# Cross attention: the low halves of the turned probabilities are taken in front of both heads' masks

### What is the reference?

```python
x = x + jnp.tanh(g_xattn[0]) * _L0_xattn_ref(_layernorm(x, axis=-1), ctx_1024, ctx_1024, mask, Wq, Wk, Wv, Wo, 16)
# inside it:
    scores = jnp.einsum('bhqd,bhkd->bhqk', qh, kh) + attn_mask
    probs = jax.nn.softmax(scores, axis=-1)
    ctx = jnp.einsum('bhqk,bhkd->bhqd', probs, vh)
```

### What was edited?

VectorE's list for a step is reordered: the subtraction of pair g-2 now stands ahead of the masks of both heads of pair g, where it stood between them. No instruction is added or taken away, and the lists of the other engines stay as they are.

```diff
                 if 0 <= g - 3:
                     heads_low(g - 3)
-                if g < STEPS:
-                    add_mask(g, 0)
                 if 0 <= g - 2 < STEPS:
                     turned_low(g - 2)
                 if g < STEPS:
+                    add_mask(g, 0)
                     add_mask(g, 1)
```

### What did one profiled run look like?

How to read it: one execution, slowest core, us unless ns; L and a number is a source line. 1 busy time by engine, 2 the same in 40 slices (tenths; PEclk the granted TensorE clock), 3 DMA queues, 4 the chain that set the end, 5 groups by cost and what they waited for, 6 DMA issues and landing times. The chain is left out here.

```text
span 3009.9 us, 59825 instructions
## 1 busy us (share of the span) xinstructions
PE 2838.4 (94%) x23360; PEld 1972.7 (66%) x23360; DVE 2446.3 (81%) x4170; ACT 1568.8 (52%) x3741; POOL 1249.8 (42%) x1411
## 2 busy tenths in 40 slices
PE   6999999998799999999999999998899999999997
PEld 4777777776355555555555555554788888888886
DVE  6888888886788888888888888886887888878875
ACT  5777777776344444544444444444343343433432
POOL 2444443443355555555555555555022222222212
PEclk9999999999899999999999999999999999999999
DMA  3111111110010110110100001005988787897881
GB/s 106 38 47 54 35 53 48 38 52 21 31 33 31 34 33 27 34 35 31 34 31 25 29 31 34 31 22 147 230 186 189 185 197 171 200 198 175 199 183 46
DMA packets 94871, 250.20 MB, mean 83 GB/s; under 512 B 10240, under 2 KB 55936, under 8 KB 78208
## 3 DMA queue, kind: packets, MB, share of 16 engines
q1 hardware_dynamic: 94592, 246.39, 32.4%
HBM read 210.70 MB, written 35.65 MB: 82 GB/s over the span
## 5 line engine op out<-in xcount | busy, mean ns | idle before, releaser
L130 PE MATMUL b_shared<-expert_weights,b_srcT 128*128 128x512 f16 (+1 forms) x4032 | 902.4, 375 | 53.7 <-DVE b_mixed L1096 40.3
L130 PEld LDWEIGHTS b_shared<-expert_weights,b_srcT 128*128 128x128 f16 x4032 | 378.3, 98 | 498.3 <-DVE b_mixed L1096 66.6
L130 PE MATMUL c_acc<-output_weights,c_scaled 128*128 128x256 f16 x4096 | 678.9, 273 | 0.0
L130 PE MATMUL c_acc<-expert_weights,c_scaled 128*128 128x256 f16 x2048 | 559.4, 273 | 1.5 <-DVE c_scaled L1631 1.5
L1727 ACT CAST c_scaled<-c_gated 128x1024 f16<-128x1024 f32 x256 | 259.1, 1012 | 504.5 <-DVE c_gated L1624 286.5
L937 POOL TENSOR_TENSOR b_partial<-b_mixed 128x512 f32<-128x512 f32 x256 | 369.2, 1443 | 244.7 <-DVE b_mixed L1096 231.4
L328 POOL TENSOR_SCALAR a_probs<-a_probs,a_inv_sum 128x256 f32<-128x256 f32 x512 | 258.2, 522 | 437.6 <-DVE a_inv_sum L380 437.6
L1235 ACT ACTIVATE b_probs<-b_pair,b_neg_max 128x256 f32<-128x256 f32 x512 | 238.7, 474 | 379.4 <-DVE b_neg_max L1103 379.4
L130 PEld LDWEIGHTS c_acc<-output_weights,c_scaled 128*128 128x128 f16 x4096 | 401.6, 98 | 49.1 <-issue 0.3
L1631 DVE TENSOR_TENSOR c_scaled<-c_gated,c_scaled 128x1024 f16<-128x1024 f32 x256 | 312.3, 1220 | 102.0 <-ACT c_scaled L1727 97.5
L1096 DVE TENSOR_TENSOR b_mixed<-b_shared,b_gate 128x512 f32<-128x512 f32 x512 | 344.1, 681 | 0.8 <-PE b_shared L130 0.8
(11 more groups left out here) (135 smaller groups left out, 4778.6 us busy)
## 6 DMA issues: line engine op xcount, KB each, us to landing
expert_weights<-gateT_scratch SPq DMA_DIRECT2D x256, 512.0 KB, 11.8
headsT_scratch<-b_headsT SPq DMA_DIRECT2D x64, 256.0 KB, 2.4
expert_weights<-headsT_scratch SPq DMA_DIRECT2D x32, 512.0 KB, 12.0
a_raw_next<-in_b_weights SPq DMA_DIRECT2D x16, 656.0 KB, 4.1
b_raw_next<-in_c_wo SPq DMA_DIRECT2D x16, 512.0 KB, 4.2
a_x_in<-in_x SPq DMA_DIRECT2D x16, 256.0 KB, 4.4
a_ctx_raw<-in_ctxT SPq DMA_DIRECT2D x16, 256.0 KB, 4.6
a_mask<-in_mask SPq DMA_DIRECT2D x16, 256.0 KB, 2.7
```

The costliest lines, as they stand in the source:

```text
L130: mm = nc.tensor.matmul(out, lhs(a), rhs(b), start=(first and n == 0), stop=(last and n == len(PASSES) - 1))
```

### How fast was the old version?

| what | us |
|---|---|
| span of the profiled execution | 3009.9 |
| busy in the whole span: TensorE, VectorE, ScalarE, GpSimd | 2838.4, 2446.3, 1568.8, 1249.8 |
| busy between 100 and 700 us of the span (cross attention): the same | 583.05, 491.57, 474.11, 245.29 |
| granted TensorE clock in that stretch | 1.00 |
| waits between 100 and 730 us: ScalarE's exponentials for the masks' row maxima | 112.5 (228 times) |
| the same stretch: TensorE for the low halves of the heads, and of the turned probabilities | 12.1 and 4.8 |

### Faster or slower?

New time over old: 1.0367, so slower.

The changed kernel takes 3124.36 us (median of 4 runs, 3123.01 to 3126.02) against 3014.81 us before: 109.6 us longer, a ratio of 1.0367 with a 95% interval of 1.0354 to 1.0380.

The account below looks back on a forecast made before the run. The prediction took a closed ring through ScalarE and VectorE to bound cross attention: 51.3 us a batch, 7.6 more than 43.7, over sixteen batches about 122 us on top of the time before, giving 3136 us, range 3105 to 3162.

Parts of the forecast that it names:

- the ring: Cross attention: turned copy, subtraction, mask 0, exponential 0, q/k copy, exponential 1, any extra copy, heads copy; 5.7 or 6.2 us.
- The 51.3 us of a batch: Cross attention, eight steps: five of 6.2 us, one about 6.15, one 6.65, one 7.55.
- The other outcome that the prediction named: Cross attention: ring has slack, masks run back to back, TensorE's 16.9 us waits go; about 3000 us, chance of faster 0.03.

Follow-up runs that it names:

- the kernel with the longer ring: Against the changed kernel, ScalarE copies the q/k product once more, into a tile nobody reads, in 126 steps; 3173.28 us.

### Why was the prediction right, and where its sum was off?

The forecast was 3136 us, with 3105 to 3162 around it; the measured time is 3124.4, against 3014.8 before. The forecast held that moving the subtraction closes a ring through ScalarE and VectorE, that the length of this ring becomes the length of a step, and that TensorE, the limit before, then idles. It summed the ring over the eight steps of a batch and took the present length of a batch off.

**The main cause, a closed ring through two engines: right.** With the subtraction in front of the first mask, ScalarE's first exponential of a step stands behind VectorE's subtraction (1.13 us from its start to the next instruction's), and that stands behind ScalarE's own copy of the turned bank (the one PSUM tile with the turned probabilities). The rest of ScalarE's list leads back to the next copy. In the trace of the changed kernel the pieces of a step follow one another with no gap of over about a tenth of a us, 6.2 us in a step in which ScalarE makes an extra copy (of v or of the transposed x) and 5.7 without, and a batch of eight steps takes 50.8 to 51.4 us where it took 44.4. What shows that the ring and not the lateness of VectorE's results sets the pace: with the subtraction behind both masks, later than in either kernel, the time is 3032.9 us; with half of it in front of the first mask 3048.6; with the whole in front but the second exponential taken out of the ring, behind the next step's copy, 3061.4 (TensorE then waits 43.6 us for GpSimd's scaling of the probabilities); with one more ScalarE copy of 0.48 us in the ring 3173.3. One premise was put too simply: the first mask was said to need the scores alone. In the code it also waits for the transposes of the pair two steps back, and so does ScalarE's copy of the turned bank; the sum does not change by it.

**TensorE stops being the limit: right.** It was busy 583 of 600 us before and 533 after, and 570 with the subtraction behind both masks. The wait that the trace shows on TensorE after the change, 45.3 us for the low halves of the heads, is what the ring leaves over: it is gone when the subtraction moves behind the masks, though the heads' halves stand where they stood. The Trainium skill (Perfetto Trace Analysis, Identifying the Most-Contended Engine) advises optimising first the engine with the highest occupancy, and judging TensorE's headroom by MFU (its share of the peak matmul work) and by the busy share of its weight loads. In the changed kernel the weight loads are busy 62% of the time between 100 and 700 us, ScalarE 66% and VectorE 73%, so by these shares the rule points at VectorE. But with the subtraction cut in two VectorE has one instruction more a step, is busy 489 of 600 us where it was busy 438, and the kernel is 76 us faster. So it was not VectorE's load that set the pace, but the order in which two engines wait for each other; the measurement decides.

**The lengths of the steps: nearly all right.** Forecast 5.7 us without an extra copy and 6.2 with one; measured 5.69 and 6.18 to 6.23. Forecast 6.65 for the step with the residual, measured 6.60. Forecast 13.75 (7.55 + 6.2) for the step with the copy of expert weights and the one behind it, measured 6.90 + 6.79 = 13.69, where the granted clock kept its full rate. The step in which VectorE normalises x was sized too long: forecast 6.15, measured 5.69, because that work ran under ScalarE's heads copy and turned copy and delayed the subtraction by less than 0.1 us.

**The base that was taken off: mis-sized.** The forecast cost of the ring was 51.3 - 43.7 = 7.6 us a batch, times sixteen, 122 us. The 43.7 was the mean interval of a batch before, from the first to the last of VectorE's residual instructions, of which there is one a batch. A full batch took 44.4 us, and the last interval, which holds the shortened steps at the end of the stage, 36.0, as these residuals of the kernel before show:

```profile
403.85 0.74 DVE L409 SCALAR_TENSOR_TENSOR a_x<-a_acc,gates,a_x_res 128x512 f32<-128x512 f32 x1
448.25 0.74 DVE L409 SCALAR_TENSOR_TENSOR a_x<-a_acc,gates,a_x_res 128x512 f32<-128x512 f32 x1
...
712.86 0.75 DVE L409 SCALAR_TENSOR_TENSOR a_x<-a_acc,gates,a_x_res 128x512 f32<-128x512 f32 x1
748.88 0.75 DVE L409 SCALAR_TENSOR_TENSOR a_x<-a_acc,gates,a_x_res 128x512 f32<-128x512 f32 x1 [1.55 <-PE a_acc L130]
```

After the change the last interval is 41.5. So the ring costs 6.4 to 7.0 us in a full batch and 5.4 in the last. Measured to the last residual it is 7.3 us up to the first residual, 96.5 over the fourteen intervals behind it and 5.4 in the last, 109.2 and not 122. A mean over a stage's ends had stood in for a steady step.

**The 51.3 us of a batch: met in part by luck.** Where the granted clock kept its full rate a batch of the changed kernel took 50.8 us; the forecast was 0.5 us over, nearly all by the step that normalises x. In most batches the clock fell for a moment, which the forecast did not have, and brought the batch to 51.3 or 51.4. Over the thirteen full batches between the first and the fourteenth residual that is about 6 us, so the time without it would be near 3118 us (an estimate from these intervals). The two errors cancel in the length of the batch; what is left of the miss is the base.

**The other outcome that the prediction named did not come about.** That was about 3000 us, in case the ring had slack and TensorE lost its 16.9 us of waits for VectorE's low halves. ScalarE's wait ahead of the second exponential did vanish (0.25 us in the step read before the change), but the one ahead of the first grew from about 0.8 us to 2.0 in the steps shown, and TensorE's waits grew to 67.4 us.

### What carries over to other kernels?

Before an instruction is moved within one engine's list, write down what it waits for and what now waits behind it, and follow that on until it comes back to the start: when two in-order engines hand work to each other twice in a step, the durations around the loop are a floor for the step, however idle each of them looks. Here work that needs ScalarE's result was put in front of work that ScalarE waits for, and a kernel limited by TensorE at 97% busy became 3.7% slower. For the size, compare steady steps with steady steps and leave the ends of a stage out of the mean.

### What was not expected of the hardware?

With the clock kept, the ring of a full batch of the changed kernel takes 50.8 us, and some batches do, but most take 51.3 to 51.4. The difference lies in one step: TensorE idles 2.33 us while VectorE first waits for and then takes the low half of the expert weights, and in ten of the twelve batches between 100 and 700 us the granted clock falls near the end of that wait. TensorE's timeline of one such batch and of one that kept its clock:

```profile
121.45 0.93 PE L130 MATMUL a_acc<-a_weights,a_headsT 128*128 128x256 f16 x6 [2.33 <-DVE a_headsT L149]
122.17 2.77 PE L130 MATMUL a_shared<-a_weights,a_ctx 128*128 128x512 f16 x6
...
429.61 0.83 PE L130 MATMUL a_acc<-a_weights,a_headsT 128*128 128x256 f16 x6 [2.33 <-DVE a_headsT L149]
430.28 1.46 PE L130 MATMUL a_shared<-a_weights,a_ctx 128*128 128x512 f16 x6
```

The same six matmuls take 2.77 us and 1.46 us. Granted clock in these stretches (the third number from the end):

```profile
120.00:124.00 4.00, 2.55 (x11) 1.34 (x12) 3.89 (x11) 1.40 (x4) 1.77 (x2) 0.76 0.42 122
124.00:128.00 4.00, 4.00 (x38) 2.42 (x37) 1.89 (x4) 3.49 (x10) 1.84 (x4) 0.82 0.49 177
...
426.00:430.00 4.00, 1.67 (x16) 1.25 (x15) 2.70 (x5) 2.80 (x5) 3.17 (x4) 1.00 0.01 4
430.00:434.00 4.00, 4.00 (x41) 2.66 (x40) 2.76 (x11) 2.60 (x10) 0.00 (x0) 1.00 0.88 294
```

0.76 and 0.82 are means of stretches partly at 1.2 and partly at 2.4 GHz. TensorE's transposes then come late, and ScalarE's next copy of the turned bank waits for them:

```profile
119.63 1.01 ACT L482 CAST a_probsT<-a_turned 128x1024 f16<-128x1024 f32 x1
...
127.04 1.01 ACT L482 CAST a_probsT<-a_turned 128x1024 f16<-128x1024 f32 x1 [0.51 <-PE a_turned L582]
```

That step takes 7.41 us where it takes 6.79 with the clock kept. The Trainium skill (TensorE: Matmul & The Clock Gate, Part 1) says that the clock follows how busy the array has lately been; the trace agrees in that between 100 and 700 us it falls only about the end of that wait, and shows that the same wait of 2.33 us does not lower it each time. In the kernel with the longer ring the granted clock was 1.00 in every 100 us stretch from 100 to 700 us, though TensorE was busier in none of them than in the changed kernel and its longest wait between 100 and 730 us was 2.8 us; why it fell in the one and not in the other was not tried.
